# Output of a windowed attention layer normalized, transposed and projected in two halves of eight heads

**Profiler page.** The page is one execution under the profiler, slowest core; times in us unless marked ns, Lnnn a source line. Parts: engine busy times, 40 slices in busy tenths (PEclk is TensorE's granted clock), DMA queues, the critical chain, the costliest instruction groups (busy, mean ns, idle before and its releaser), DMA issues.

```text
span 929.5 us, 13360 instructions; the slowest of 8 cores (925.0 to 929.5 us)
## 1 busy us (share of the span) xinstructions
PE 684.8 (74%) x4625; PEld 343.7 (37%) x4625; DVE 523.4 (56%) x1019; ACT 418.3 (45%) x449; POOL 17.2 (2%) x36
## 2 busy tenths in 40 slices
PE   0000279888888888888888888888888888888874
PEld 0000134444444444444444444444444444444432
DVE  4235334566666666556555656666666665656532
ACT  0000144555555545545454555555555555555540
POOL 7000000000000000000000000000000000000000
PEclk9999999999999999999999999999999999999995
DMA  8991733445444454454434554354555455544421
GB/s 160 187 182 45 158 69 57 103 102 102 97 92 92 97 95 98 103 102 82 86 83 103 103 103 102 93 90 92 102 93 101 102 103 96 88 92 93 65 58 56
DMA packets 193041, 91.28 MB, mean 98 GB/s; under 512 B 179272, under 2 KB 179656, under 8 KB 192976
## 3 DMA queue, kind: packets, MB, share of 16 engines
q1 hardware_dynamic: 188368, 82.04, 42.9%
q0 software_dynamic: 4608, 8.39, 5.8%
HBM read 37.98 MB, written 16.78 MB: 59 GB/s over the span
## 4 chain that ended last, share of the span: by engine, by line
DVE 33%; PE 30%; ACT 12%; issue 12%; DMA 9%; SPq 2%; DVEq 1%; ACTq 0%
PE p_proj L489 17%; PE p_av L585 13%; DMA scr<-rhst 6%; DVE bfp L331 4%; DVE sm L250 3%; DVE scr L375 3%; ACT scr L437 3%; DVE scr L364 3%; DVE sm L240 3%; ACT bfp L432 3%; ACT q32t L429 3%; DMA bfp<-bfp 3%; DVE scr L355 2%; DVE scr L246 2%; ACT bfp L417 2%
## 5 line engine op out<-in xcount | busy, mean ns | idle before, releaser
L489 PE MATMUL p_proj<-wbf,bfp 128*128 128x512 bf16 x1536 | 355.9, 381 | 45.7 <-DMA bfp<-bfp 17.7
L489 PEld LDWEIGHTS p_proj<-wbf,bfp 128*128 128x128 bf16 x1536 | 144.2, 98 | 222.8 <-issue 70.1
L585 PE MATMUL p_av<-wbf,bfp 128*128 128x512 bf16 x512 | 119.5, 388 | 57.1 <-DVE sm L275 29.5
L459 ACT ACTIVATE scr<-scr 128x1024 f32<-128x1024 f32 x32 | 33.8, 1057 | 230.5 <-DVE scr L355 230.5
L351 DVE SCALAR_TENSOR_TENSOR scr<-p_proj,sm,scr 128x512 f32<-128x512 f32 x32 | 24.0, 750 | 180.8 <-PE p_proj L489 180.8
L489 PE MATMUL p_proj<-qrhs,bfp 128*128 128x512 bf16 x512 | 115.8, 379 | 1.1 <-ACT bfp L444 1.1
L585 PEld LDWEIGHTS p_av<-wbf,bfp 128*128 128x128 bf16 x512 | 48.7, 99 | 127.5 <-issue 76.8
L429 ACT ACTIVATE q32t<-scr,sm 128x1024 int32<-128x1024 f32 x32 | 37.2, 1162 | 91.1 <-DVE bfp L309 91.1
L331 DVE TENSOR_TENSOR bfp<-bfp,mstd_s 128x2048 bf16<-128x2048 bf16 x60 | 71.0, 1222 | 4.5 <-ACT bfp L407 4.2
L489 PEld LDWEIGHTS p_proj<-qrhs,bfp 128*128 128x128 bf16 x512 | 50.0, 98 | 61.8 <-issue 1.5
L465 PE MATMUL p_av<-ident_s,sm 128*8 128x128 f32 x1 | 0.4, 369 | 93.5 <-DVE bfp L309 93.5
(11 more groups left out here) (60 smaller groups left out, 700.4 us busy)
## 6 DMA issues: line engine op xcount, KB each, us to landing
scr<-x SPq DMA_DIRECT2D x32, 512.0 KB, 5.4
y<-scr SPq DMA_DIRECT2D x32, 512.0 KB, 3.0
scr<-rhst SPq DMA_DIRECT2D x8, 512.0 KB
bfp<-bfp SPq DMA_TRANSPOSE x160, 3.3
wbf<-wqt POOLq DMA_DIRECT2D x8, 256.0 KB, 15.5
wbf<-wkt POOLq DMA_DIRECT2D x8, 256.0 KB, 25.6
wbf<-wvt POOLq DMA_DIRECT2D x8, 256.0 KB, 36.3
wbf<-wot POOLq DMA_DIRECT2D x8, 256.0 KB, 46.4
```

The costliest lines, as they stand in the source:

```text
L459: I(lambda c=c: scalar.activation(scr[:, GS[c % 2]:GS[c % 2] + 1024], scr[:, GPRE:GPRE + 1024], AF.Tanh, scale=0.5), "a", ("silu", c))
L489: mms.append(lambda kc=kc, half=half: tensor.matmul(p_proj[:, half * 512:(half + 1) * 512], lhs_t[:, lhs_base + kc * 128:lhs_base + kc * 1 ...
L585: mms.append(lambda kc=kc, half=half, c=c: tensor.matmul(p_av[:, half * 512:(half + 1) * 512], bfp2[:, AOT[c % 2] + kc * 128:AOT[c % 2] + ...
```

**Starting point.**

| | before |
|---|---|
| time, median of 3 | 931.21 us (930.54 to 933.04) |
| profiled execution | 931.07 us, span 929.5 us |
| TensorE matmul busy | 684.8 us (74%) |
| VectorE busy | 523.4 us (56%) |
| ScalarE busy | 418.3 us (45%) |
| chain that ended last | VectorE 33%, TensorE 30%, ScalarE 12%, issue 12%, DMA 9% |
| granted TensorE clock, mean | 0.985 to 0.989 over the cores |

**Reference program.**

```
xn = layernorm(x)                                   # x [2, 2048, 1024]
q, k, v = xn @ Wq.T, xn @ Wk.T, xn @ Wv.T           # 16 heads of 64
attn = softmax over the last 128 keys (causal band) of q k^T / 8
s = (attn @ v) @ Wo.T
g = silu( int8(xn) @ int8(rhs) * scales )           # int8 by row / column maxima
y = x + s * g
```

**Change tried.** VectorE normalizes heads 0 to 7 as soon as the first AV group is there, then heads 8 to 15. SyncE issues a transpose for each half, on semaphores of their own. The output projection waits for the first half before its first matmul and for the second before the fifth of its eight contraction blocks. The exponential of the second group of scores is two instructions of 128x1024 instead of one of 128x2048, and the first AV group, which overwrites the banks of the first piece, waits for that piece alone.

```diff
--- before.py
+++ after.py
@@ -108,7 +108,8 @@
         p_av = es.enter_context(nc.psum_tensor("p_av", [128, 1024], F32))
 
         sem_names = (["ldw", "st", "v", "a", "t", "trs", "lwq", "lwk", "lwv", "lwo"]
-                     + [f"{k}{p}" for k in ("trxn", "trql", "trq", "trk", "trao")
+                     + [f"{k}{p}" for k in ("trxn", "trql", "trq", "trk", "trao",
+                                            "traoa")
                         for p in (0, 1)]
                      + ["lx0", "lx1", "lx2", "lx3"])
         SEMS = {n: es.enter_context(nc.semaphore("s_" + n)) for n in sem_names}
@@ -185,9 +186,15 @@
                       f"trq{c % 2}", ("trq", c), 16)
                 if 0 <= i < nchunk:
                     c = i
+                    ap4 = lambda off: bass.AP(bfp2, off, [[BFP2_COLS, 128], [128, 4],
+                                                          [1, 128]])
+                    W(sync, "v", ("ao0", c))
+                    I(lambda c=c, ap4=ap4: sync.dma_start_transpose(
+                        ap4(AOT[c % 2]), ap4(AO[c % 2])),
+                      f"traoa{c % 2}", ("trao0", c), 16)
                     W(sync, "v", ("ao", c))
-                    I(lambda c=c: sync.dma_start_transpose(
-                        ap3(bfp2, BFP2_COLS, AOT[c % 2]), ap3(bfp2, BFP2_COLS, AO[c % 2])),
+                    I(lambda c=c, ap4=ap4: sync.dma_start_transpose(
+                        ap4(AOT[c % 2] + 512), ap4(AO[c % 2] + 512)),
                       f"trao{c % 2}", ("trao", c), 16)
                 if 0 <= i + 1 < nchunk:
                     c = i + 1
@@ -332,13 +339,23 @@
                           "v", ("e0m" if g == 0 else "e1m", c))
                 if 0 <= i < nchunk:
                     c = i
+                    W(vector, "t", ("ava", c))
+                    SW(lambda: vector.reciprocal(
+                        sm[:, RSUM:RSUM + 8],
+                        bass.AP(p_sc, 64, [[2048, 128], [128, 8]])))
+                    aov = bass.AP(bfp2, AO[c % 2], [[BFP2_COLS, 128], [64, 8], [1, 64]])
+                    pavv = bass.AP(p_sc, 0, [[2048, 128], [128, 8], [1, 64]])
+                    rsv = bass.AP(sm, RSUM, [[64, 128], [1, 8], [0, 64]])
+                    I(lambda a=aov, p=pavv, r=rsv: vector.tensor_tensor(a, p, r, ALU.mult),
+                      "v", ("ao0", c))
                     W(vector, "t", ("av", c))
                     SW(lambda: vector.reciprocal(
-                        sm[:, RSUM:RSUM + 16],
-                        bass.AP(p_sc, 64, [[2048, 128], [128, 16]])))
-                    aov = bass.AP(bfp2, AO[c % 2], [[BFP2_COLS, 128], [64, 16], [1, 64]])
-                    pavv = bass.AP(p_sc, 0, [[2048, 128], [128, 16], [1, 64]])
-                    rsv = bass.AP(sm, RSUM, [[64, 128], [1, 16], [0, 64]])
+                        sm[:, RSUM + 8:RSUM + 16],
+                        bass.AP(p_sc, 1024 + 64, [[2048, 128], [128, 8]])))
+                    aov = bass.AP(bfp2, AO[c % 2] + 512,
+                                  [[BFP2_COLS, 128], [64, 8], [1, 64]])
+                    pavv = bass.AP(p_sc, 1024, [[2048, 128], [128, 8], [1, 64]])
+                    rsv = bass.AP(sm, RSUM + 8, [[64, 128], [1, 8], [0, 64]])
                     I(lambda a=aov, p=pavv, r=rsv: vector.tensor_tensor(a, p, r, ALU.mult),
                       "v", ("ao", c))
                 if 0 <= i + 2 < nchunk and i >= -1:
@@ -404,8 +421,11 @@
                     W(scalar, "t", ("sc1", c))
                     if c >= 1:
                         W(scalar, "v", ("e1m", c - 1))
-                    I(lambda: scalar.activation(bfp2[:, ERAW + 2048:ERAW + 4096],
-                                                p_sc[:, 0:2048], AF.Exp, scale=0.125),
+                    I(lambda: scalar.activation(bfp2[:, ERAW + 2048:ERAW + 3072],
+                                                p_sc[:, 0:1024], AF.Exp, scale=0.125),
+                      "a", ("e1h", c))
+                    I(lambda: scalar.activation(bfp2[:, ERAW + 3072:ERAW + 4096],
+                                                p_sc[:, 1024:2048], AF.Exp, scale=0.125),
                       "a", ("e1", c))
                 if 0 <= i + 1 < nchunk:
                     c = i + 1
@@ -560,9 +580,10 @@
                     PROJ(c, "v", bfp, XNT[c % 2], wbf, 2 * 8192)
                 if 0 <= i < nchunk:
                     c = i
-                    W(tensor, "a", ("e1", c))
+                    W(tensor, "a", ("e1h", c))
                     W(tensor, "v", ("e0m", c))
                     AVS(c, 0)
+                    W(tensor, "a", ("e1", c))
                     W(tensor, "v", ("e1m", c))
                     AVS(c, 1)
                 if 0 <= i + 1 < nchunk:
@@ -574,13 +595,16 @@
                          half1_wait=lambda c=c: W(tensor, "a", ("vev", c)))
                 if 0 <= i < nchunk:
                     c = i
-                    Wv(tensor, f"trao{c % 2}", 16 * (c // 2 + 1))
+                    Wv(tensor, f"traoa{c % 2}", 16 * (c // 2 + 1))
                     if c >= 1:
                         W(tensor, "v", ("comb", c - 1))
                     if c == 0:
                         Wv(tensor, "lwo", 128)
                     mms = []
                     for kc in range(8):
+                        if kc == 4:
+                            mms.append(lambda c=c: Wv(
+                                tensor, f"trao{c % 2}", 16 * (c // 2 + 1)))
                         for half in range(2):
                             mms.append(lambda kc=kc, half=half, c=c: tensor.matmul(
                                 p_av[:, half * 512:(half + 1) * 512],
```

**After the run.** Faster: a run takes 6.4% less time than it did.

| | before | after |
|---|---|---|
| time, median | 932.84 us | 872.62 us |
| ratio after / before | | 0.9364, 95% interval 0.9352 to 0.9376 |
| profiled execution | 931.07 us, span 929.5 us | 873.47 us, span 871.9 us |
| idle time before the output projection | 57.1 us | 5.1 us |
| VectorE / ScalarE busy | 523.4 / 418.3 us | 530.2 / 420.3 us |

The kernel became 6.4% faster. A few executions fell into a slower state (896.2 us after, 944.4 and 979.4 before); the ratios in this document leave such executions out.

A forecast was written before the change was run, and what follows sets the result against it. The prediction took TensorE's fixed order, with its wait before the output projection, as the bound: 1.6 us x 31 is 50 us, less 3 for late landings, 47 us gained, so 884 us, range 874 to 902.

The forecast's parts named there:

- a hole of 1.6 us per chunk: TensorE's wait from K projection's end (524.29) to output projection (about 525.9) nearly all closes: 1.6 us x 31, 50 us.
- 3 us come off for late landings: Half transposes before the output projection that land late: 3 us taken off the 50 us gain, leaving 47 us.
- the added work is hidden: Some 0.3 us each on VectorE and ScalarE, and an issue of up to 1.22 us, fall where those engines wait anyway.
- the rest of the loop follows TensorE forward: FFN product, VectorE's run from its eviction to the masks, AV and K stay unchanged and move forward with TensorE.
- The rival (940 us): Second half transpose lands no earlier than the whole, later transposes up to 1.2 us late, 0.3 us extra per chunk; slower: 0.03.

**Why the direction was right and the size too small.**

**The main cause.** TensorE stood still between the K projection and the output projection of each chunk, because the transposed attention output was not there; the change starts the chain to it earlier and closes this hole, and the time fell from 932.8 to 872.6 us. Idle time before the output projection fell from 57.1 to 5.1 us while the span fell from 929.5 to 871.9 us. When the kernel before was given another operand for the output projection, one that is long in place, with all other work unchanged, it took 867.5 us: the hole was worth 65.5 us, and the change takes 60.2 of them.

**What in the change does it.** Undoing single parts of the changed kernel (872.6 us) gave:

| undone | us | one iteration, us | idle before the output projection, us | first matmul of the K projection to first of the output projection, us (median) |
|---|---|---|---|---|
| nothing | 872.6 | 22.88 | 5.1 | 3.45 |
| the split of the exponential | 873.9 | 22.84 | 4.2 | 3.45 |
| the late wait for the second half | 906.9 | 23.88 | 32.6 | 4.33 |
| the split of the transpose, and with it the late wait | 911.0 | 24.03 | 38.5 | 4.67 |
| the split of the normalization | 911.8 | 24.07 | 38.5 | 4.67 |
| all (kernel before) | 932.8 | 24.68 | 57.1 | 5.26 |

(The changed kernel's records lack the K projection's first matmul in most iterations; its 3.45 is counted from the first weight load, which comes 0.03 us earlier.) No part brings the gain alone. Of 1.8 us per iteration, the early normalization without split transposes brings 0.65, split transposes with a late wait but no early start 0.61, and split transposes with the early start but no late wait 0.80. The last column shows why. TensorE is ready at 3.45 us (with the operand long in place it starts then), and it starts later only if a transpose that it awaits is late, each time about 0.25 us after the landing. Counted from the K projection's first matmul, as issue + landing + 0.25, this gives for the whole transpose of before 1.93 + 3.1 + 0.25 = 5.3; behind a normalization in halves 1.35 + 3.1 + 0.25 = 4.7; for the first half without the early start 1.93 + 2.5 + 0.25 = 4.7; for the second half awaited first 1.64 + 2.4 + 0.25 = 4.3; and for the first half of the changed kernel 0.36 + 2.4 + 0.25 = 3.0, which is in time, while its second half, at 4.3, is wanted only at 5.2, behind eight matmuls. The first half needs the early start, and the second needs the matmuls as cover.

**The step that failed: a hole of 1.6 us per chunk.** The forecast gain was 1.6 us x 31 = 50 us, less 3 us for late landings. The first term was mis-sized: the hole was 1.84 us per chunk on average, 57 us in the 31 chunks. From the first weight load of the K projection to the first matmul of the output projection the 31 chunks took 165.6 us in the kernel before and 108.5 us with the operand long in place. I took the K projection to end where its row ends, 3.62 us after its start. Rows of successive matmul groups overlap: with the operand long in place the output projection's first matmul starts 3.45 us after the K projection's first (560.17 to 563.62), and that is 5 us over the run. The rest, 2 us, is that I took one iteration for all: the idle time by row ends is 52.0 us in these 31 chunks, since the wait was up to 2.3 us in some. The page's own mean of 1.8 us per chunk was no better guide, as it holds the 5.1 us of the last chunk.

**Step: 3 us come off for late landings.** About right. The halves land 2.4 to 2.5 us after their issue at the median, below the 2.6 to 3.1 that I allowed, but some land late, and the changed kernel's 31 chunks took 111.2 us from weight load to matmul against the 108.5 with the operand in place: 2.7 us. So 54.3 us of the 57.1 were gained.

**Step left out: the last chunk.** It has no K projection to hide behind, so the earlier first half counts in full. The sum gave it nothing. From the first matmul of the output projection before the last to the end the kernel before took 34.8 us (894.7 to 929.5) and the changed one 32.2 (839.7 to 871.9), another 2.7 us. Together 54.3 + 2.7 = 57.0 us; the spans differ by 57.6. The remaining 0.6 us holds the stretch at 1.2 GHz in the kernel before (at 400.3 us, in one of the longer holes; it made 16 matmuls take 5.17 us in place of 3.61), which no step of the prediction foresaw, less about 1 us by which other parts of the changed kernel's loop became longer. The timed runs differ by 60.2 us; the further 2 us or so between timed and profiled executions I haven't traced.

**Step: the added work is hidden.** Right, to about 1 us over the run. VectorE works 6.8 us more and ScalarE 2.0 us more over the run, and SyncE issues 32 transposes more of 1.2 us each, yet the iteration is only 0.09 us longer than in the kernel with the operand long in place, which has neither that wait nor the added work. With the exponential back in one piece nothing changed.

**Step: the rest of the loop follows TensorE forward.** Right. FFN product, eviction, layer norm and masks kept their lengths, and TensorE's waits for them too: before the AV groups it waited 32.5 us for VectorE between 200 and 886 us in the kernel before and 31.6 us between 200 and 830 us in the changed one. The K and next-input transposes now have 1.8 us less until TensorE wants them; of that only 2.6 us in two waits before a projection can be seen. (The page after also shows 61.2 us of idle time before the Q, K and V matmuls instead of 45.7; that is a gap in the records, 1473 of 1536 matmuls: the first matmul of Q and of K is missing in most iterations and reads as idle time. With the exponential back in one piece, where no record is missing, it is 48.0 us.)

**The rival (940 us): a half transpose costs as much queue and DMA time as a whole one, so that the second half lands no earlier than the whole did.** Its premise is half true. A half's issue takes 1.19 us and a whole one's 1.22, so the second half is issued at least 1.2 us behind the first. But it lands sooner than the whole did: with both halves awaited before the first matmul, TensorE started 4.3 us after the K projection's first matmul instead of 5.3, and the kernel took 906.9 us, still less than before. With the late wait this queue time is hidden.

**What to carry to other kernels.**

When an operand is made in a chain (matmul, normalization, transpose) and the consumer contracts over it block by block, cut the whole chain at the same place, and let the consumer wait for each part where it uses it: here splitting only the normalization, or only the transpose, was worth a third of the gain, and both with the late wait 60 us. Measure such a hole from first matmul to first matmul against a chunk where nothing is waited for, not from the end of a modelled row, and look at the last chunk by itself, where nothing covers the chain. A variant that takes another operand and leaves the dependency out gives the floor in one run, and tells when to stop.

**What the runs showed of the hardware.**

- A transpose of 128x512 values in place of 128x1024 kept the issuing engine as long (median 1192 ns against 1217) and landed in 2.4 us instead of 3.1. Half the data saves 0.7 us, so about 1.7 us (3.1 minus twice 0.7) don't depend on the size, if the rest goes with the bytes; that is an estimate from two sizes, which can't test it. The Trainium skill, "DMA: Bandwidth & Descriptors", section "Anatomy of one DMA — SWDGE (gpsimd) path", gives each DMA a fixed part of about 2.0 us and a part that goes with the bytes; it has this for DMAs issued from GpSimd. By its rate of 436 GB/s the 128 KB that a half saves would be worth 0.3 us, an estimate from that page; the rows here show 0.7, so these transposes from SyncE don't follow it in the part that goes with the bytes.
- In the kernels that awaited a transpose, TensorE's first matmul came 0.25 us after the landing (median), whether a whole transpose was awaited or a half.
- The issue of the first half took 1.43 to 1.93 us in 13 iterations and 1.19 in the other 19 when it was issued 0.4 us into the K projection, and never more than 1.18 us when it was issued 1.9 us into it (normalization in one piece). What it met there I haven't traced.
- The last output projection ran slowly in every version. The timelines of the last chunk, the kernel before and then the changed kernel:

```profile
914.57 1.22 SPq L189 DMA_TRANSPOSE bfp<-bfp  x1
...
917.86 5.90 PE L585 MATMUL p_av<-wbf,bfp 128*128 128x512 bf16 x16 [5.06 <-DMA bfp<-bfp]
```

```profile
857.73 1.20 SPq L192 DMA_TRANSPOSE bfp<-bfp  x1
...
859.11 1.19 SPq L196 DMA_TRANSPOSE bfp<-bfp  x1
...
860.84 5.35 PE L609 MATMUL p_av<-wbf,bfp 128*128 128x512 bf16 x15 [2.91 <-DMA bfp<-bfp]
```

  Sixteen matmuls take 5.90 us there, where the same in the loop take 3.61; with the operand long in place they still took 5.61. The granted clock is 1.00 nearly everywhere in the loop (200 to 900 us before, 200 to 850 after) and 0.59 on average in the last 19 us of the kernel before, 0.60 in the last 16 of the changed one and 0.75 in the last 14 with the operand long in place. 0.50 is 1.2 GHz. In the kernel before it fell at 905.4 us, while TensorE waited 3.76 us for ScalarE's exponential of the last chunk:

```profile
906.39 0.27 PE L506 MATMUL p_sc<-bfp 128*128 128x128 bf16 x1 [3.76 <-ACT bfp L394]
...
902.00:905.40 3.40, 0.63 (x12) 0.45 (x9) 3.29 (x4) 1.98 (x2) 0.00 (x0) 1.00 0.00 0
905.50:922.00 16.50, 8.08 (x58) 4.90 (x59) 5.27 (x6) 2.62 (x2) 0.00 (x0) 0.50 0.16 48
```

  That is 12 us before the last output projection, and in the changed kernel it fell in the same wait, at 851.1 us. So it isn't the hole before the last output projection that lowers the clock.
